# A routing weight carried in each slot's row, and scatters ordered by choice

**Trace summary.** One profiled execution on the slowest core, in us unless ns is written; L12 is line 12 of the kernel. 1 busy time (PEld: TensorE's weight loads), 2 busy tenths in 40 slices (PEclk: granted clock), 3 DMA queues, 4 the chain that ended last, 5 costly groups with the idle time before them and its releaser, 6 DMA issues.

```text
span 619.1 us, 13335 instructions
## 1 busy us (share of the span) xinstructions
PE 533.6 (86%) x4058; PEld 459.7 (74%) x4058; DVE 449.5 (73%) x1096; ACT 380.5 (61%) x802; POOL 369.2 (60%) x310
## 2 busy tenths in 40 slices
PE   1797898898998998897779999999999999999930
PEld 1486777675666666564569999999999999999830
DVE  5878878865656665764268888888888888889820
ACT  2445211145666665656348888888888888888720
POOL 2378524451775575776016777777767677777760
PEclk9998989998999999979789999999999999999975
DMA  8899991044964774853249999999999999999756
GB/s 265 305 255 332 257 357 48 2 111 71 208 160 136 164 191 138 258 184 118 90 126 203 249 257 244 250 243 240 253 239 252 245 252 250 255 252 252 159 69 136
DMA packets 89759, 124.99 MB, mean 202 GB/s; under 512 B 9661, under 2 KB 65918, under 8 KB 89460
## 3 DMA queue, kind: packets, MB, share of 16 engines
q1 hardware_dynamic: 66404, 92.19, 52.5%
q0 software_dynamic: 23312, 32.26, 28.1%
HBM read 58.99 MB, written 54.79 MB: 184 GB/s over the span
## 4 chain that ended last, share of the span: by engine, by line
PE 42%; issue 12%; DMA 12%; POOL 10%; DVE 9%; SPq 7%; ACT 6%; DVEq 0%; POOLq 0%; ACTq 0%
PE bank L648 11%; PE bank L650 9%; PE bank L649 9%; POOL slot_rows L583 6%; DMA out<-y,ids 5%; SPq L403 3%; PE bank L735 3%; DMA sums<-y,ids 3%; PE bank L913 2%; POOL out L611 2%; PE bank L934 2%; DVE mx L1563 2%; PE bank L751 2%; POOL sums L611 1%; DMA QS<-qhi 1%
## 5 line engine op out<-in xcount | busy, mean ns | idle before, releaser
L611 POOL DMA_INDIRECT out<-y,ids x64 | 103.0, 1610 | 69.5 <-ACT y L1235 43.4
L1563 DVE TENSOR_REDUCE mx<-bank 128x2 f32<-128x512 f32 x128 | 85.4, 690 | 54.1 <-PE bank L719 49.7
L611 POOL DMA_INDIRECT sums<-y,ids x64 | 101.3, 1583 | 35.1 <-issue 22.2
L583 POOL DMA_INDIRECT slot_rows<-XE,posi x96 | 93.2, 971 | 34.4 <-issue 34.4
L1180 ACT ACTIVATE EX<-bank 128x512 f32<-128x512 f32 x128 | 74.8, 604 | 61.0 <-PE bank L735 60.4
L648 PE MATMUL bank<-GH,xTH 128*128 128x352 f32 x256 | 93.7, 366 | 1.0 <-DVE xTL L1328 1.0
L650 PE MATMUL bank<-GH,xTL 128*128 128x352 f32 x256 | 83.1, 325 | 0.0
L649 PE MATMUL bank<-GL,xTH 128*128 128x352 f32 x256 | 82.5, 322 | 0.0
L648 PE MATMUL bank<-DH,aTH 88*128 88x256 f32 x256 | 73.9, 289 | 7.9 <-DVE aTL L1328 7.6
L649 PE MATMUL bank<-DL,aTH 88*128 88x256 f32 x256 | 72.4, 283 | 0.0
L650 PE MATMUL bank<-DH,aTL 88*128 88x256 f32 x256 | 72.4, 283 | 0.0
(11 more groups left out here) (163 smaller groups left out, 1410.5 us busy)
## 6 DMA issues: line engine op xcount, KB each, us to landing
raw<-wgu SPq DMA_DIRECT2D x64, 352.0 KB
slot_rows<-fill SPq DMA_DIRECT2D x64, 272.0 KB, 6.3
xin<-slot_rows SPq DMA_DIRECT2D x64, 272.0 KB, 5.0
raw<-wd SPq DMA_DIRECT2D x64, 176.0 KB
QS<-qhi SPq DMA_DIRECT2D x32, 128.0 KB
KS<-khi SPq DMA_DIRECT2D x32, 128.0 KB
sums<-fill SPq DMA_DIRECT2D x9, 256.0 KB, 5.8
base<-x SPq DMA_DIRECT2D x4, 512.0 KB, 8.9
```

Source lines behind the costliest of these rows:

```text
L583: pool.indirect_dma_start(xs_d, bass.IndirectOffsetOnAxis(ap=posi[:, i:i + 1], axis=0), XE[:, i // K, :], None).then_inc(scat_in, 16)
L611: pool.indirect_dma_start(sums[n], bass.IndirectOffsetOnAxis(ap=ids[:, c % 4, j:j + 1], axis=0), y[:, c % 4, j, :], None, compute_op=ALU.a ...
L1563: nc.vector.tensor_reduce(mx[:, b % 2, :, h], s_bank(n)[:, :] .rearrange("p (j n) -> p j n", j=2), AX.X, ALU.max, negate=True)\
```

**Starting point.**

| what | value |
|---|---|
| median of three runs | 622.18 us (621.81 to 624.41) |
| the profiled execution, its time and its span | 620.72 us, 619.1 us |
| busy: TensorE, VectorE, ScalarE, GpSimd | 533.6, 449.5, 380.5, 369.2 us |
| scatters: 96, busy, mean of one, idle before them | 93.2 us, 971 ns, 34.4 us |
| load of an expert's rows: size, median from issue to landing | 272 KB, 5.0 us |
| loads of an expert's weights | 352 KB and 176 KB |
| 400 to 450 us: TensorE, VectorE, ScalarE, GpSimd busy | 48.91, 43.76, 42.24, 36.86 us |

**Task.**

```python
xn = _layernorm(x)
x = x + attention(xn) + moe(xn)
# moe:
scores = softmax(x @ gate_w.T)
topk_w, topk_ids = top_k(scores, 6)
topk_w = topk_w / (sum(topk_w) + EPS)
comb[t, topk_ids[t]] += topk_w[t]
g, u = split(einsum('th,efh->tef', x, w_gate_up))
act = silu(g) * u * comb[:, :, None]
routed = einsum('tef,ehf->th', act, w_down)
return routed + shared
```

**Patch.** A column of the row that was padding (C_WT) now holds one weight. Before the scatters of a group of four tiles, GpSimd copies the weight of the choice at hand into that column; scatters go choice by choice over all 16 tiles, and from the second choice on a copy waits until the same group's earlier scatters have landed. VectorE no longer looks up weights, ScalarE scales by the column in the loaded row and signals once per expert. The row load waits for the token numbers and for the scaled output of the expert that used the buffer, where it waited for the transposes and the looked-up weight.

```diff
-            sp.wait_ge(xt_full, BODY * i + (c - 3))
-            sp.wait_ge(wcol_ok, BODY * i + (c - 3))
+            sp.wait_ge(ids_ok, BODY * i + (c - 3))
+            sp.wait_ge(y_ok, BODY * i + (c - 3))
...
             if e == 0:
-                sp.wait_ge(scat_in, 16 * TILES * K)
+                for g in range(4):
+                    sp.wait_ge(scat_in[g], 16 * (TILES // 4) * K)
...
+        GROUP = TILES // 4
+
         def scatter(first, n):
 
             for i in range(first, first + n):
-                pool.indirect_dma_start(xs_d, bass.IndirectOffsetOnAxis(ap=posi[:, i:i + 1], axis=0),
-                                        XE[:, i // K, :], None).then_inc(scat_in, 16)
+                k, t = divmod(i, TILES)
+                g = t // GROUP
+                if t % GROUP == 0:
+                    if k:
+                        pool.wait_ge(scat_in[g], 16 * GROUP * k)
+                    link(pool.tensor_copy(XE[:, t:t + GROUP, C_WT:C_WT + 1], XE[:, t:t + GROUP, C_W + k:C_W + k + 1]))
+                pool.indirect_dma_start(xs_d, bass.IndirectOffsetOnAxis(ap=posi[:, t * K + k:t * K + k + 1], axis=0),
+                                        XE[:, t, :], None).then_inc(scat_in[g], 16)
...
-            pool.wait_ge(y_ok, 2 * BODY * i + (2 * c + 2))
+            pool.wait_ge(y_ok, BODY * i + (c + 1))
...
-            wait(y_ok, 2 * BODY * i + 2 * (c - 2) + 2)
+            wait(y_ok, BODY * i + c - 1)
...
                 if j == 0:
                     wait(dn_full, BODY * i + c + 1)
-                    wait(wcol_ok, BODY * i + c + 1)
                     wait(y_free, BODY * i + c - 2)
-                nc.scalar.activation(y[:, c % 4, j, :], PB[OT_B[c % 2]][:, j * D:(j + 1) * D],
-                                     ACT.Copy, scale=wcol[:, c % 4, j:j + 1]).then_inc(y_ok, 1)
+                last = nc.scalar.activation(y[:, c % 4, j, :], PB[OT_B[c % 2]][:, j * D:(j + 1) * D],
+                                            ACT.Copy, scale=xin[:, c % 4, j, C_WT:C_WT + 1])
+            last.then_inc(y_ok, 1)
...
-        def weights_of(i, c):
+        def ids_of(i, c):
 
             s = c % 4
             wait(r_in[s], 16 * (BODY // 4 * i + c // 4) + 16)
             wait(y_free, BODY * i + c - 2)
-            nc.vector.tensor_copy(ids[:, s, :], xin[:, s, :, C_TOK].bitcast(i32))
-            nc.vector.tensor_scalar_add(ecur[:, s:s + 1], ecur[:, s:s + 1], 4.0).then_inc(w_step, 1)
-            wait(w_step, 2 * BODY * i + 2 * c + 1)
-            nc.vector.scalar_tensor_tensor(out=wtmp[:, :, :], in0=xin[:, s, :, C_IDX:C_IDX + K],
-                                           scalar=ecur[:, s:s + 1], in1=xin[:, s, :, C_W:C_W + K],
-                                           op0=ALU.is_equal, op1=ALU.mult).then_inc(w_step, 1)
-            wait(w_step, 2 * BODY * i + 2 * c + 2)
-            nc.vector.tensor_reduce(wcol[:, s, :], wtmp[:, :, :], AX.X, ALU.add).then_inc(wcol_ok, 1)
+            nc.vector.tensor_copy(ids[:, s, :], xin[:, s, :, C_TOK].bitcast(i32)).then_inc(ids_ok, 1)
```

More of the change, by code:

```diff
@@ L50, in block_kernel @@
     ROW = 272
-    C_IDX, C_W, C_TOK = D, D + K, D + 2 * K
+    C_IDX, C_W, C_TOK, C_WT = D, D + K, D + 2 * K, D + 2 * K + 1
     GN, GO = 2 * F, DC * 2 * F
@@ L98, in block_kernel @@
     iota_e = sb("iota_e", [P, E], f32)
-    ecur = sb("ecur", [P, 4], f32)
     bq = sb("bq", [P, 4], f32)
@@ L112, in block_kernel @@
     rden = sb("rden", [P, 2, 2, 4], f32)
-    wcol = sb("wcol", [P, 4, 2], f32)
-    wtmp = sb("wtmp", [P, 2, K], f32)
     ids = sb("ids", [P, 4, 2], i32)
@@ L193, in block_kernel @@
     ov_y = sb("ov_y", [P, D], f32, a)
-    ov_c = sb("ov_c", [P, 4], f32, a)
     ov_id = sb("ov_id", [P, 2], i32, a)
@@ L236, in block_kernel @@
     ont_ok, base_ok, out_w = sem("onT_ok"), sem("base_ok"), sem("out_written")
-    scat_in = sem("rows_scattered")
+    scat_in = [sem(f"rows_scattered{g}") for g in range(4)]
     w_in = [sem(f"w_in{s}") for s in range(4)]
@@ L247, in block_kernel @@
     merged = sem("sums_merged")
-    wcol_ok, w_step, dh_ok = sem("wcol_ok"), sem("wcol_step"), sem("down_hi_ok")
+    ids_ok, dh_ok = sem("ids_ok"), sem("down_hi_ok")
     ov_e_ok, ov_in, ov_xT_full, ov_xT_ok = sem("ov_e_ok"), sem("ov_in"), sem("ov_xT_full"), sem("ov_xT_ok")
     ov_gu, ov_silu, ov_mul, ov_at = sem("ov_gu"), sem("ov_silu"), sem("ov_mul"), sem("ov_at")
-    ov_s = sem("ov_step")
     ov_at_ok, ov_dn, ov_y_ok, ov_add, ov_w = (sem("ov_at_ok"), sem("ov_dn"), sem("ov_y_ok"),
@@ L511, in _ @@
                        allow_small_or_imprecise_dtypes=True))
-        link(pool.iota(ecur[:, :], pattern=[[1, 4]], base=-4, channel_multiplier=0,
-                       allow_small_or_imprecise_dtypes=True))
         link(pool.memset(XE[:, :, C_TOK + 1:ROW], 0.0))
@@ L1674, in step @@
             if not last:
-                weights_of(i, c + 1)
+                ids_of(i, c + 1)
         for n in range(SLOT_END):
@@ L1685, in _ @@
                 rows_low(0, 0)
-                weights_of(0, 0)
+                ids_of(0, 0)
             elif n == UP0_SLOT + 1:
@@ L1720, in _ @@
         down_low(0, 0)
-        weights_of(0, 1)
+        ids_of(0, 1)
         act_low(0, 0)
@@ L1725, in _ @@
         down_low(0, 1)
-        weights_of(0, 2)
+        ids_of(0, 2)
         for c in range(2, BODY):
@@ L1753, in _ @@
                       .then_inc(ov_xT_ok, 1)
[L1754 to L1760, removed]
                     nc.vector.tensor_copy(ov_id[:, 0:1], ov_x[:, C_TOK:C_TOK + 1].bitcast(i32))
@@ L1768, in _ @@
                     ve.wait_ge(ov_dn, j + 1)
-                    ve.wait_ge(ov_s, 3 * j + 3)
-                    nc.vector.tensor_scalar(ov_y[:, :], PB[3][:, 0:D], ov_c[:, 1:2], None, ALU.mult)\
+                    nc.vector.tensor_scalar(ov_y[:, :], PB[3][:, 0:D], ov_x[:, C_WT:C_WT + 1], None, ALU.mult)\
                       .then_inc(ov_y_ok, 1)
```

**Effect.** Slower: a run takes 1.2% more time than it did.

The changed kernel took 629.21 us (median of 16 runs, 625.54 to 633.22) beside 621.98 us before (16 runs, 616.87 to 627.18). The ratio is 1.0125, with a 95% interval from 1.0097 to 1.0153: slower by 1.25%, about 7 us. Ratios here leave disturbed runs out, so they need not be the quotient of the medians.

The account below looks back on a forecast made before the run. GpSimd was taken to set the time at the scatters' end, and TensorE, nearly never idle at 4.24 us per expert, the loop. The sum was 622.2 + 2.8 - 2.2, about 622.8 us, range 618 to 630.

Parts of the forecast that it names:

- this case: Loop's row load, waiting for weighted outputs four experts back, lands 0.7 us late: about 634 us; slower 0.32 overall.
- the term that was put at nothing: Row load in the loop: thought to land sooner, not directly behind 528 KB of weights; small margin, no loss summed.
- the ring of four buffers: Row buffers in the expert loop: with 5.0 us loads, would turn in about 4.43 us instead of 4.24.
- The end of the scatters: Last 36 scatters before the first expert's rows: nine GpSimd copies at 0.3 us each, 2 to 3.5 us later.
- The gain from VectorE: Loop over 64 experts: VectorE loses three small operations, about 0.5 us per expert; 1 to 3 us back.

Follow-up runs that it names:

- the late release alone: Kernel before, with only the row load waiting for the scaled output, signalled once per expert: 628.05 us (4 runs), ratio 1.0141.
- the weights put first again: Changed kernel, with each row load behind the next expert's weight load on SyncE's queue instead of ahead of it: 673.14 us (one run).

**Why the prediction was right in its range and wrong in its sum.**

**The main cause.** In the changed kernel the load of an expert's rows waits for the scaled output of the expert that used the buffer four places earlier, because the routing weight is now read from that buffer to the end. That leaves one period of TensorE, 4.24 us, from the load's issue to the transposes, and the load takes 4.3 us in the median and up to 5.6. TensorE waited 17 times and 9.8 us in all for rows in the loop, where it had not waited for them before. In the profiled executions 56 expert periods in the middle of the loop took 249.38 us instead of 242.98; with this wait alone put into the kernel before they took 249.99, with the new scatters alone 243.34. Putting the wait alone into the kernel before gave a ratio of 1.0141 (1.0063 to 1.0220), as much as the whole change with 1.0125 (1.0097 to 1.0153). Taking it out of the changed kernel gave 1.0035 (0.9987 to 1.0084); by the medians, 625.45 us between 629.21 with the wait and 621.73 before the change, about half of the loss came back, by the ratios some 70%. Making the rows later still, in one run 1.51 instead of 0.22 us after the output, cost 44 us more.

**The step that failed.** The prediction priced this case at 634 us, but left it out of the sum because the load would land sooner when it does not stand directly behind 528 KB of weights. It did land sooner, at 4.3 instead of 5.0 us in the median. But the room from the issue was 4.24 us, about what the prediction had worked out (4.44 from the output's end, of which 0.22 go by before the issue), and when half of the loads are longer than that, TensorE waits. So the step that failed is the term that was put at nothing: a load that lands sooner in the median was taken for one that lands in time. The forecast of 622.8 us was 6.4 us short of the measured 629.21.

**The price of that case was wrong too.** The prediction spread the lateness over the ring of four buffers, 4.43 us per expert for a load of 5.0 us. The trace shows that the chain closes over two experts: from the transposes 4.04 us to the end of the output, 0.22 to the issue, then the load, then the transposes two experts on. A load of 5.0 us every time would give (4.04 + 0.22 + 5.0) / 2 = 4.63 us per expert, some 25 us over 64 experts and not 12. A load of 4.3 every time gives 4.28, some 3 us over 64 experts. The loads of one execution lay between 3.0 and 5.6 us in the loop, and the measured loss lies between the two. That 629.21 still lies in the range of 618 to 630 us, by 0.8 us, is therefore partly luck: by the chain that the trace shows, the load of 5.0 us that the price assumed would have given about 647 us, and only because the load came out shorter did the loss stay small.

The row load itself was hard to price. The Trainium skill, "DMA: Bandwidth & Descriptors", section "Anatomy of one DMA — SWDGE (gpsimd) path", fits a transfer by 2.0 us plus its bytes over 436 GB/s, which for the 272 KB gives an estimate of 2.6 us and rows in good time. That fit is for the other kind of queue than SyncE's, and this trace does not agree with it in the loop: its shortest row load took 3.0 us, the median 4.3, with the profile's busy share of the DMA engines at 1.00 to 1.03 between 345 and 550 us.

**The end of the scatters.** The prediction had nine copies at 0.3 us on the path, 2 to 3.5 us. A copy takes 0.2 us, and four scatters with one take 5.30 us instead of 5.06, 0.24 us more. From the first of the last 36 scatters to the end of the last it was 45.80 us before and 47.60 after; the copy ahead of the first is hidden, as expected. TensorE's first transposes of loaded rows came 1.76 us later. So the term had the right mechanism and was somewhat too large. The scatters' part alone measured 1.0060 (1.0014 to 1.0106), about 3.7 us, the smaller part of the loss. The 1.8 us of the copies lie within that interval; whether the rest is real is open.

**The gain from VectorE.** One to three us were expected from about half a microsecond less VectorE work per expert. VectorE's busy time did fall, by 18.1 us or 0.28 per expert, but TensorE's waits for it ahead of the down products stayed (7.6 us over the span before, 6.9 after), and VectorE waited longer for GpSimd to free a buffer (9.9 us before, 14.1 after). With both the scatters and the shorter VectorE work, but without the late load, the ratio was 1.0035; with the scatters alone it was 1.0060; the intervals overlap, so a gain is not shown.

**What does not add up.** The late load alone (1.41%) and the scatters alone (0.60%) make more than the whole change (1.25%). The intervals are wide enough for that, and VectorE's saving may hold a part of it; this was not told apart. Nor was the landing of the output adds, which was the largest part of the chain in an execution of 629.22 us without a late row in the loop.

**What to carry to other kernels.**

Before a value is read from an input buffer at the end of a pipeline instead of the start, count from the trace when the buffer comes free, when its next contents are wanted, and how long that load takes while the loop is running; here a saving of 0.28 us per expert on an engine with room came with a prefetch lead cut from 7.1 us (a row load issued at 442.21 us before, for transposes at 449.33) to 4.24. Follow the wait until it comes back to the same instruction to see over how many steps the chain closes: it may be fewer than there are buffers. A small copy of what is needed late keeps the early release.

**What the runs showed of the hardware that was not expected.**

The same 272 KB load took 5.0 us in the median in the kernel before, issued directly behind 528 KB of weights, and 4.3 us in the changed kernel, issued ahead of them. With the late release alone it took 4.2 us, with the weights put first again 4.8. Within the loop of the changed kernel's profiled execution it lay between 3.0 and 5.6 us. What sets the time of a single load was not told apart, but with a spread of more than two microseconds a margin of some tenths is none.
